# A recurrent scan's gates by prefix scans, and z's parts summed on VectorE

## What was changed

Each gate's four slots now stand side by side in `turn`, and the state's high and low halves alternate in `hst`, of which a product takes 8 columns in place of 32 (of which 8 held data). z's parts are summed by one VectorE reduction after z's transpose, and GpSimd's two additions go. For n, the product with r and the sum become one prefix scan over 64 elements (`state = keep * state + part`, with keep 0, 1, 1, r over the slots high, bias, low and input; the high slot restarts the sum). For the state, the scan runs over pairs: keep 0 and 1 - z, parts tanh and z * h; it is done twice, once into f16 for the high half, once into f32.

The order of the slots is high, bias, low, input, so that r would multiply the sum of the first three.

```diff
-        hcur = sb("hcur", [P, KT, COLS], F16)
-        turn = sb("turn", [P, 2, 3, KT, 4 * HALFC], F32)
+        hst = sb("hst", [P, 1 + KT * B * 2], F16)
+        turn = sb("turn", [P, 2, 3, COLS // 8, KT * B * 4], F32)
...
+        states = hst[:, 1:].rearrange("p (k b s) -> p k b s", k=KT, s=2)
+        hi, lo = states[:, :, :, 0], states[:, :, :, 1]
+        new_hi = hst[:, 0:KT * B * 2]
+        def turned_into(u, gate):
+            return turn[:, u, gate].rearrange("p j (k c s) -> p k j c s", k=KT, s=2)[:, :, :, :, 0]
+        def blocks_of(bank):
+            return ps[:, bank, 0:P].rearrange("p (k j c) -> p k j c", k=KT, c=2 * B)
+        gate_r, gate_z = slots_of(keep_r[:])[:, :, :, 3], pairs_of(keep_z[:])[:, :, :, 1]
+        cand, zh = pairs_of(parts_h[:])[:, :, :, 0], pairs_of(parts_h[:])[:, :, :, 1]
+        h_full = pairs_of(hnew[:])[:, :, :, 1]
...
-            def z_sum(g, u):
-                pool.wait_ge(z_turned, g + 1)
-                pool.wait_ge(gates_set, g + 1)
-                slot = turn[:, u, 1].rearrange("p k (s c) -> p s k c", c=HALFC)
-                nc.gpsimd.tensor_tensor(zs[:], slot[:, 0, :, 0:B], slot[:, 1, :, 0:B], ALU.add).then_inc(z_added, 1)
-                pool.wait_ge(z_added, g + 1)
-                nc.gpsimd.tensor_tensor(uz[:], zs[:], slot[:, 3, :, 0:B], ALU.add).then_inc(uz_ready, 1)
...
             def early(g, u):
                 dve.wait_ge(r_done, g + 1)
-                nc.vector.transpose(turn[:, u, 0, :, 0:COLS], ps[:, RB, 0:P].rearrange("p (k c) -> p k c", c=COLS)).then_inc(r_turned, 1)
+                nc.vector.transpose(turned_into(u, 0), blocks_of(RB)).then_inc(r_turned, 1)
...
-                nc.vector.transpose(turn[:, u, 1, :, 0:COLS], ps[:, ZB, 0:P].rearrange("p (k c) -> p k c", c=COLS)).then_inc(z_turned, 1)
+                nc.vector.transpose(turned_into(u, 1), blocks_of(ZB)).then_inc(z_turned, 1)
+                dve.wait_ge(z_turned, g + 1)
+                nc.vector.tensor_reduce(uz[:], slots_of(turn[:, u, 1, 0]), AX.X, ALU.add).then_inc(uz_ready, 1)
...
-                nc.vector.tensor_tensor(parts_of(turn[:, u, 2])[:, :, :, 0:3], parts_of(turn_n[:])[:, :, :, 0:3],
-                                        r[:].unsqueeze(3).to_broadcast([P, KT, B, 3]), ALU.mult).then_inc(n_scaled, 1)
-                dve.wait_ge(n_scaled, g + 1)
-                nc.vector.tensor_reduce(npre[:], parts_of(turn[:, u, 2]), AX.X, ALU.add).then_inc(n_ready, 1)
+                nc.vector.tensor_tensor_scan(npre[:], keep_r[:], turn[:, u, 2, 0], 0.0, ALU.mult, ALU.add).then_inc(n_ready, 1)
...
-                nc.vector.tensor_tensor(fresh[:], cand[:], omz[:], ALU.mult).then_inc(fresh_done, 1)
-                dve.wait_ge(fresh_done, g * 3 + 1)
-                nc.vector.tensor_tensor(hi, fresh[:], zh[:], ALU.add).then_inc(fresh_done, 1)
-                nc.vector.tensor_tensor(h[:], fresh[:], zh[:], ALU.add).then_inc(fresh_done, 1)
-                dve.wait_ge(fresh_done, g * 3 + 3)
-                nc.vector.tensor_tensor(lo, h[:], hi, ALU.subtract).then_inc(h_ready, 1)
+                nc.vector.tensor_tensor_scan(new_hi, keep_z[:], parts_h[:], 0.0, ALU.mult, ALU.add).then_inc(fresh_done, 1)
+                nc.vector.tensor_tensor_scan(hnew[:], keep_z[:], parts_h[:], 0.0, ALU.mult, ALU.add).then_inc(fresh_done, 1)
+                dve.wait_ge(fresh_done, g * 2 + 2)
+                nc.vector.tensor_tensor(lo, h_full, hi, ALU.subtract).then_inc(h_ready, 1)
...
-                                mm = pe.matmul(ps[j * COLS:(j + 1) * COLS, bank, 0:P], hcur[:, k], whh[:, s, k, at:at + P],
+                                mm = pe.matmul(ps[j * COLS:j * COLS + 2 * B, bank, 0:P], hst[:, 1 + 2 * B * k:1 + 2 * B * (k + 1)], whh[:, s, k, at:at + P],
```

More of the change, by code:

```diff
@@ L25 @@
 CREDIT = 1
-COLS, HALFC = 32, 16
+COLS = 32
 GIS = 4
@@ L801, in scan_and_ffn @@
         gis = sb("gis", [P, GIS, B, TB], F32)
-        hcur = sb("hcur", [P, KT, COLS], F16)
-        turn = sb("turn", [P, 2, 3, KT, 4 * HALFC], F32)
-        turn_n = sb("turn_n", [P, KT, 4 * HALFC], F32)
+        hst = sb("hst", [P, 1 + KT * B * 2], F16)
+        turn = sb("turn", [P, 2, 3, COLS // 8, KT * B * 4], F32)
+        keep_r = sb("keep_r", [P, KT * B * 4], F32)
+        npre = sb("npre", [P, KT * B * 4], F32)
+        keep_z = sb("keep_z", [P, KT * B * 2], F32)
+        parts_h = sb("parts_h", [P, KT * B * 2], F32)
+        hnew = sb("hnew", [P, KT * B * 2], F32)
         hb = sb("hb", [P, 2, 2, KT, B, TB], F16)
@@ L807, in scan_and_ffn @@
         uz = sb("uz", [P, KT, B], F32)
-        r = sb("r", [P, KT, B], F32)
         z = sb("z", [P, KT, B], F32)
[L810 to L815, removed]
         w13 = sb("w13", [P, 2, 2, KT, P], BF16)
@@ L846, in scan_and_ffn @@
         h_ready, r_done, z_done, n_done = sem("h_ready"), sem("r_done"), sem("z_done"), sem("n_done")
-        r_turned, z_turned, n_turned, n_scaled = sem("r_turned"), sem("z_turned"), sem("n_turned"), sem("n_scaled")
-        ur_ready, uz_ready, n_ready, gates_set, kept, z_added = (
-            sem("ur_ready"), sem("uz_ready"), sem("n_ready"), sem("gates_set"), sem("kept"), sem("z_added"))
+        r_turned, z_turned, n_turned = sem("r_turned"), sem("z_turned"), sem("n_turned")
+        ur_ready, uz_ready, n_ready, gates_set, kept = (
+            sem("ur_ready"), sem("uz_ready"), sem("n_ready"), sem("gates_set"), sem("kept"))
         r_ready, z_ready, cand_ready, copied = sem("r_ready"), sem("z_ready"), sem("cand_ready"), sem("copied")
@@ L861, in scan_and_ffn, with slots_of, pairs_of @@
         UB = (3, 7)
-        hi, lo = hcur[:, :, 0:B], hcur[:, :, HALFC:HALFC + B]
-        def parts_of(tile):
-            return tile.rearrange("p k (s c) -> p k c s", c=HALFC)[:, :, 0:B]
+        states = hst[:, 1:].rearrange("p (k b s) -> p k b s", k=KT, s=2)
+        hi, lo = states[:, :, :, 0], states[:, :, :, 1]
+        new_hi = hst[:, 0:KT * B * 2]
+        def slots_of(tile):
+            return tile.rearrange("p (k b s) -> p k b s", k=KT, s=4)
+        def turned_into(u, gate):
+            return turn[:, u, gate].rearrange("p j (k c s) -> p k j c s", k=KT, s=2)[:, :, :, :, 0]
+        def blocks_of(bank):
+            return ps[:, bank, 0:P].rearrange("p (k j c) -> p k j c", k=KT, c=2 * B)
+        def pairs_of(tile):
+            return tile.rearrange("p (k b s) -> p k b s", k=KT, s=2)
+        gate_r, gate_z = slots_of(keep_r[:])[:, :, :, 3], pairs_of(keep_z[:])[:, :, :, 1]
+        cand, zh = pairs_of(parts_h[:])[:, :, :, 0], pairs_of(parts_h[:])[:, :, :, 1]
+        h_full = pairs_of(hnew[:])[:, :, :, 1]
         def need(eng, sem, count):
@@ L951, in _ @@
             pool.sem_inc(copied, CREDIT)
-            nc.gpsimd.memset(hcur[:], 0.0).then_inc(h_zero, 1)
+            nc.gpsimd.memset(hst[:], 0.0).then_inc(h_zero, 1)
             nc.gpsimd.memset(turn[:], 0.0).then_inc(h_zero, 1)
+            nc.gpsimd.memset(keep_z[:], 0.0).then_inc(h_zero, 1)
+            nc.gpsimd.memset(keep_r[:], 1.0).then_inc(h_zero, 1)
             nc.gpsimd.memset(dwT[:], 0.0).then_inc(dwT_zero, 1)
-            pool.wait_ge(h_zero, 2)
+            pool.wait_ge(h_zero, 4)
+            nc.gpsimd.memset(slots_of(keep_r[:])[:, :, :, 0], 0.0).then_inc(h_zero, 1)
             def gates(blk, t):
@@ L961, in gates @@
                     pool.wait_ge(gi_in[blk % 2], blk // 2 * M3 * 16)
-                nc.gpsimd.tensor_copy(turn[:, t % 2, :, :, 3 * HALFC:3 * HALFC + B].rearrange("p g k b -> p (g k) b"),
-                                      gi[blk % 2][:, :, :, t]).then_inc(gates_set, 1)
+                nc.gpsimd.tensor_copy(turn[:, t % 2, :, 0].rearrange("p g (k b s) -> p g k b s", k=KT, s=4)[:, :, :, :, 3],
+                                      gi[blk % 2][:, :, :, t].rearrange("p (g k) b -> p g k b", k=KT)).then_inc(gates_set, 1)
             def copy_states(blk, t):
@@ L968, in copy_states @@
                     pool.wait_ge(up_done, (blk - 1) * NCH)
-                nc.gpsimd.tensor_copy(hb[:, blk % 2, :, :, :, t].rearrange("p s k b -> p k s b"),
-                                      hcur[:].rearrange("p k (s c) -> p k s c", c=HALFC)[:, :, :, 0:B]).then_inc(copied, 1)
+                nc.gpsimd.tensor_copy(hb[:, blk % 2, :, :, :, t].rearrange("p s k b -> p k b s"),
+                                      states).then_inc(copied, 1)
             def products(f, c):
@@ L996, in _ @@
             gates(0, 0)
-            z_sum(0, 0)
             for blk in range(NBLK):
@@ L1014, in _ @@
                             products(f, c)
-                    if blk * TB + i + 1 < S:
-                        z_sum(blk * TB + i + 1, (i + 1) % 2)
             f = NBLK - 1
@@ L1023, in _ @@
         def _(act):
-            nc.scalar.activation(r[:], h[:], ACT.Sigmoid).then_inc(primed, 1)
+            nc.scalar.activation(z[:], h[:], ACT.Sigmoid).then_inc(primed, 1)
             act.wait_ge(primed, 1)
+            act.wait_ge(h_zero, 5)
             act.wait_ge(dwT_zero, 1)
@@ L1064, in early @@
```

(35 more changed lines are left out.)

## What the kernel has to compute

```python
def cell(h, x):
    gi = x @ W_ih + b_ih
    gh = h @ W_hh + b_hh
    i_r, i_z, i_n = jnp.split(gi, 3, axis=-1)
    h_r, h_z, h_n = jnp.split(gh, 3, axis=-1)
    r = jax.nn.sigmoid(i_r + h_r)
    z = jax.nn.sigmoid(i_z + h_z)
    n = jnp.tanh(i_n + r * h_n)
    h_new = (1.0 - z) * n + z * h
    return (h_new, h_new)
xs = jnp.swapaxes(inputs, 0, 1)
_, hs = jax.lax.scan(cell, initial_state, xs)
```

## Where the time went without the edit

| | us |
|---|---|
| time, median of 3 (lowest, highest) | 2645.22 (2643.61, 2646.7) |
| span of the profiled execution | 2643.6 |
| TensorE products busy | 2511.9 |
| TensorE weight loads busy | 1953.6 |
| VectorE busy | 1874.4 |
| ScalarE busy | 976.4 |
| GpSimd busy | 1127.4 |

### Its profile

How to read it: one execution, slowest core, us unless ns; L and a number is a source line. 1 busy time by engine, 2 the same in 40 slices (tenths; PEclk the granted TensorE clock), 3 DMA queues, 4 the chain that set the end, 5 groups by cost and what they waited for, 6 DMA issues and landing times.

```text
span 2643.6 us, 158486 instructions
## 1 busy us (share of the span) xinstructions
PE 2511.9 (95%) x69202; PEld 1953.6 (74%) x69202; DVE 1874.4 (71%) x7064; ACT 976.4 (37%) x3445; POOL 1127.4 (43%) x2952
## 2 busy tenths in 40 slices
PE   7788988789999999999999999999999999999999
PEld 3334333458887888888888888888888888888887
DVE  5656666546667787877777887878887888878622
ACT  5465544443333333333333333333333333333222
POOL 3313121013333555455555545554554555455454
PEclk9899998999999999999999999999999999999999
DMA  4100000000112333333233333333332333232254
GB/s 171 44 19 18 19 2 2 2 13 30 50 50 62 101 94 98 93 99 93 84 105 93 101 90 99 96 94 97 98 96 88 101 101 98 85 93 88 83 157 138
DMA packets 146182, 207.96 MB, mean 79 GB/s; under 512 B 16465, under 2 KB 86481, under 8 KB 145361
## 3 DMA queue, kind: packets, MB, share of 16 engines
q1 hardware_dynamic: 144336, 193.63, 23.9%
q10 hardware_dynamic: 1152, 4.19, 0.4%
HBM read 184.13 MB, written 13.63 MB: 75 GB/s over the span
## 4 chain that ended last, share of the span: by engine, by line
PE 70%; DVE 4%; issue 1%; POOL 1%; ACT 1%; DMA 1%; DVEq 0%; POOLq 0%; ACTq 0%
PE ps L1284 28%; PE ps L1317 24%; PE ps L1332 12%; PE ps L1296 6%; DMA w<-in_w 1%; DVE turn_n L1165 1%; DVE turn L1168 1%; DVE npre L1171 1%; DVE fresh L1178 0%; DVE hcur L1183 0%; DVE hcur L1180 0%; ACT cand L1072 0%; POOL hidf L977 0%; DVE h L1181 0%; POOL hid L989 0%
## 5 line engine op out<-in xcount | busy, mean ns | idle before, releaser
L1284 PE MATMUL ps<-whh,hcur 128*32 128x128 f16 x49152 | 794.8, 220 | 29.7 <-DVE hcur L1183 12.8
L1284 PEld LDWEIGHTS ps<-whh,hcur 128*32 128x32 f16 x49152 | 696.1, 97 | 163.7 <-DVE hcur L1183 132.4
L1317 PE MATMUL ps<-hb,w 128*128 128x256 f16 x6400 | 783.9, 273 | 1.3 <-DMA w<-in_w 1.0
L1317 PEld LDWEIGHTS ps<-hb,w 128*128 128x128 bf16 x6400 | 590.3, 98 | 110.6 <-DMA w<-in_w 3.3
L969 POOL COPY hb<-hcur 128x32 f16<-128x32 f16 x512 | 169.6, 331 | 665.1 <-DVE hcur L1183 665.1
L1065 ACT ACTIVATE r<-ur 128x16 f32<-128x16 f32 x512 | 110.6, 216 | 887.1 <-DVE ur L1159 887.1
L1332 PE MATMUL ps<-hid,w 128*128 128x256 f16 x3200 | 428.3, 273 | 2.2 <-POOL hid L989 1.8
L1332 PEld LDWEIGHTS ps<-hid,w 128*128 128x128 bf16 x3200 | 312.4, 98 | 39.7 <-issue 3.0
L977 POOL TENSOR_TENSOR hidf<-up 128x256 f32<-128x256 f32 x400 | 291.6, 729 | 95.0 <-POOL hid L989 52.8
L989 POOL TENSOR_TENSOR hid<-hidf,hid 128x256 f16<-128x256 f32 x400 | 269.1, 673 | 58.6 <-ACT hid L1061 58.6
L1156 DVE STREAM_TRANSPOSE turn<-ps 128x128 f32<-128x128 f32 x512 | 161.9, 316 | 166.6 <-PE ps L1284 155.4
(11 more groups left out here) (162 smaller groups left out, 2845.9 us busy)
## 6 DMA issues: line engine op xcount, KB each, us to landing
w<-in_w SPq DMA_DIRECT2D x400, 256.0 KB, 2.7
w<-in_w SPq DMA_DIRECT2D x400, 128.0 KB, 2.7
gi_scratch<-gis SPq DMA_DIRECT2D x72, 128.0 KB, 1.7
spare<-gi_scratch SPq DMA_DIRECT2D x36, 128.0 KB, 2.8
gi<-gi_scratch SPq DMA_DIRECT2D x36, 128.0 KB, 2.8
x2T<-in_xT SPq DMA_DIRECT2D x4, 1024.0 KB, 7.4
out<-xo ACTq DMA_DIRECT2D x8, 512.0 KB, 4.4
stage<-in_W_hh SPq DMA_DIRECT2D x3, 1024.0 KB, 5.5
```

Source lines behind the costliest of these rows:

```text
L1284: mm = pe.matmul(ps[j * COLS:(j + 1) * COLS, bank, 0:P], hcur[:, k], whh[:, s, k, at:at + P], start=(k + s == 0), stop=(k == KT - 1 and s ...
L1317: mm = pe.matmul(ps[:, UB[u], w * TOK:(w + 1) * TOK], w13[:, u, w, k], hb[:, f % 2, s, k].rearrange("p b t -> p (b t)"), start=(w + k + s ...
```

## Measured

The edit saved 0.98% of the run time.

| | before | after |
|---|---|---|
| time, median (lowest to highest), us | 2645.66 (2643.61 to 2646.7) | 2620.2 (2617.11 to 2621.58) |
| span of the profiled execution, us | 2643.6 | 2619.8 |
| VectorE busy, us | 1874.4 | 1717.7 |
| GpSimd busy, us | 1127.4 | 909.6 |
| TensorE products busy, us | 2511.9 | 2496.2 |

The times are of four executions each. The ratio after to before is 0.9902 (95% interval 0.9888 to 0.9916): 25 us faster, where 87 were forecast.

A forecast was written before the change was run, and what follows sets the result against it. The prediction took the state-to-state ring to bound steps, with TensorE waiting 132.4 us; three terms summed to minus 0.33 us a step, more than the wait, so two thirds, about 87 us, was counted: 2558 us, range 2520 to 2620.

The forecast's parts named there:

- The direction: Whole kernel: faster by over 0.2% at chance 0.82, within 0.2% at 0.05, slower at 0.13.
- that TensorE's work would set most steps: Recurrence steps: with the ring shortened by more than the wait, TensorE's own work sets most steps.
- Minus 0.33 us a step in the ring: Ring of the step shown: three terms, plus 0.17, minus 0.34 and minus 0.16 us, sum to minus 0.33 us.
- z's sum on VectorE: Between z's and n's transposes: the n transpose starts 0.53 us after z's instead of 0.36, plus 0.17 us.
- n's scan in place of a product and a reduction: From scaling to tanh: one 64-element scan at 0.26 us plus 0.03 handover replaces 0.63 us, minus 0.34 us.
- the pair scans: From fresh to the low half: two overlapping 32-element scans make 0.35 us in place of 0.51, minus 0.16 us.
- Two thirds of the 132.4 us: TensorE's idle time before the scan's weight loads, put down to the state's low half: about 87 us of it gained.
- At three times the cost an element: Dependent scan elements: scans take 0.50 and 0.32 us, ring plus 0.15 us a step, kernel near 2722 us.
- The narrow operand: Recurrent products on TensorE: narrower stationary operand priced at nothing, since the streamed 128 columns stay.
- that the ring is hardly shorter beside the experts: Rival after the traces, steps beside experts: with the filler cut the kernels stay 1% apart, about 2528 us; no chance given.
- That z's move made the gain: Rival after the traces: GpSimd's late z sum had held the step; putting it back gives about 2640 us; no chance given.
- That the gap belongs to the wait for the state: Rival after the traces, gap ahead of gate products: 400 added 8-column products cost 20 us, about 2640; no chance given.

## Review

### Why the prediction was right about the ring and wrong about the time

The main cause of the outcome: the change took about 0.3 us a step out of the ring (from one state through the gates to the next), and TensorE's own stream let only 25 us in all of that through. A step's 96 gate products, its fillers (the experts' products between the gate products of two steps) and the gaps at the change between them take TensorE 3.52 us with 18 fillers and 3.74 with 20; the ring, as steps with few fillers show it, fell from 3.58 us to 3.29, below both. Steps with 18 fillers went from 3.63 to 3.52, steps with 20 stayed at 3.74. With a third scan put in the ring the kernel took 2623.98 us against 2620.2 (ratios to before 0.9906 and 0.9902): the ring has slack. With 400 plain 128-column products added on TensorE it took 2641.31 (0.9969, some 18 us more): TensorE's time counts about in full.

- *The direction, and that TensorE's work would set most steps: right.* Steps with 20 fillers moved by 0.01 us alone (3.744 to 3.735).
- *Minus 0.33 us a step in the ring: right, in part by luck.* The second step, which has no fillers, takes 3.61 us before (579.52 to 583.13) and 3.28 after (584.54 to 587.82). Term by term there: z's sum on VectorE plus 0.10 (forecast plus 0.17), n's scan in place of a product and a reduction minus 0.28 (minus 0.34), the pair scans minus 0.12 (minus 0.16); and r's reduction, whose four slots now stand side by side, fell from 262 to 220 ns and gave 0.04, which was not forecast. Every term was off by 0.04 to 0.07, and the misses cancel.
- *Two thirds of the 132.4 us that TensorE's weight loads waited for the state (88 us; the forecast has 87) would be gained: wrong, and this is the step that failed.* The idle time before a group of loads was taken whole as a wait for the releaser it names. But 0.21 us of it stand in every step, whoever is named: at the change from the fillers' 128-column weights to the gate products' narrow ones. 448 steps beside experts x 0.21 = 94 us can't be gained by a faster ring. The gaps in this stage sum to 125.7 us before, so at most about 32 were to be had; they fell to 98.4, by 27. In steps with 20 fillers the named releaser had merely landed inside the gap. The fixed gap could be read before the change: 49 of the first 64 steps show 0.21 us that the profile puts down to nobody.
- *At three times the cost an element the scans would make it slower: ruled out.* The scan of 64 elements takes 292 ns and that of 32 (f32) 200, 2.9 ns for each further element against the 1.9 assumed; three times would be 5.6.
- *The narrow operand is worth nothing: nearly right.* The 96 loads of a step take 1.33 us in place of 1.35, and the gap behind them 0.114 in place of 0.105; a step with 20 fillers gained 0.01.

The rivals: that the ring is hardly shorter beside the experts falls with a third of the experts' products left out of both kernels (2575.41 us before and 2492.39 after, 3.2% apart in place of 1.0%). That z's move made the gain falls with z's sum put back on GpSimd (2628.07 us, ratio to before 0.9923, its interval overlapping that of the kernel after). That the gap belongs to the wait for the state falls with 400 added 8-column products on constant weights, which have the same 0.21 us ahead of them where they stand between fillers: 2686.1 us, where the same products with 128 columns took 2641.31.

### What to carry to other kernels

Before you count an engine's idle time as a wait, look for the smallest gap at the same place where nobody could have held it up: only what lies above that can be gained, whatever releaser is named. Where one engine is filled by the program with a set number of pieces of other work a step, compare the ring with that engine's own sum for each kind of step; a ring shortened below the sum gives no more, and the next gain is fewer pieces, or fewer switches, on that engine.

### What the runs showed of the hardware

- A switch from 128-column weights to 32- or 8-column ones costs TensorE a gap of 0.21 us between the weight loads, and 0.11 on the way back behind the gate products. For one 8-column product between fillers the gaps there and back are 0.24 us more than for a plain product, and the step is 0.20 us longer. The Trainium skill, "TensorEngine Tiling (Array Packing)", section "Key Properties", says that changing the tiling mode drains TensorE; gaps at each change agree with it, and the drain itself is not seen in the traces. The two gaps of 0.32 us leave the weight loads idle for 164 us in 512 steps; at 0.20 us a step some 100 us of this kernel's time would go to the switch, by estimate.
- VectorE's scan costs 2.9 ns for each further element (292 ns for 64, 200 for 32), the reduction of 64 elements whose four summands stand side by side 220 ns, where the same with gaps between them took 262.
- Gate products break off in mid-sequence without a releaser, and the more often the faster TensorE takes its products: counting stalls of over 0.15 us and weight loads a microsecond beside experts, 7 stalls (2.5 us) at 30.0 in the kernel before with fewer fillers, 39 (14.3 us) at 30.8 before, 51 (21.5 us) at 31.3 after, 156 (58.4 us) at 31.6 after with fewer fillers. In the kernel with 156 stalls, 79 of the 155 distances from one to the next are 127 or 128 products, and many others near multiples of that (381, 508). The instruction queue of both pages moves 8.91 MB in 544 packets, 16.4 KB each. The Trainium skill, "Runtime: NRT & Kernel Launch", section "Instruction fetch mechanics", has the instructions refilled in blocks of 16 KiB or 256 instructions, at a cost that is mostly hidden. A product is a load and a multiplication, so by that figure a block holds some 128 products, as an estimate. The 16.4 KB of a packet agree with that size. That the stalls are late instructions was not tried by a run of its own, and stays open.
